# A graph network of five SAGE convolutions: TensorE's step order, and the weight preparation beside the edge tables

### What is the reference?

```python
def _sage_conv(x, src, dst, Wl, b, Wr):            # the form of all five
    agg = segment_sum(x[src], dst, N)
    cnt = segment_sum(ones(E), dst, N)
    return (agg / maximum(cnt, 1.0)[:, None]) @ Wl + b + x @ Wr

h  = relu(_sage_conv(x, ...W1))                    # a1: 128 -> 128, weights transposed
x  = _layernorm(x + _sage_conv(h, ...W2))          # a2: 128 -> 128, weights transposed
g  = relu(_sage_conv(x, ...V1))                    # b1: 128 -> 256
g  = relu(_sage_conv(g, ...V2))                    # b2: 256 -> 256
x  = _layernorm(x + _sage_conv(g, ...V3))          # b3: 256 -> 128
```

### What does the change do?

The block of the weights is gone. Its loads, transposes and copies are made in the block of the edge tables: the loads stand on SyncE's queue behind the first seven edge loads, the ten other edge loads are issued by ScalarE, TensorE's transposes stand ahead of its first matmul there, ScalarE makes the copies and high parts, VectorE the low parts. In both kinds of pass TensorE's step is in another order.

```diff
@@ edge_tables
+        weights.scratch(c)
@@ block.sync
-            sp.wait_ge(s_fill.sem, 5)
+            sp.wait_ge(s_fill.sem, 3)
             for tile, shift in ((d_here, 0), (d_prev, -1), (d_next, 1)):
                 scan_layout(tile, shift)
-            for tile, arr in ((r_src, src1), (r_dst, dst1)):
...
+            weights.loads(sp)
             sp.wait_ge(s_v.sem, K_REC)
+        @block.scalar
+        def _(act):
+            act.wait_ge(s_fill.sem, 5)
+            for tile, arr in ((r_src, src1), (r_dst, dst1)):
...
+            weights.copies(act)
@@ block.vector
+            weights.clears(v)
             v.wait_ge(s_load.sem, 16 * N_LOADS)
...
+            weights.low_parts(v)
             v.wait_ge(s_rec.sem, 16 * (1 + RB))
@@ block.tensor
+            weights.turns(pe)
             pe.wait_ge(s_v.sem, 6)
@@ narrow_pass and wide_pass, TensorE
             def step(g, p):
...
-                if g is not None:
-                    at = places(g)
-                    if not is_last(g) and flat is None:
-                        turn_nodes(g.plus(1))
-                    multiply(g, at, 0)
+                if g is not None and not is_last(g) and flat is None:
+                    turn_nodes(g.plus(1))
                 q = turned_before(g, p)
                 if q is not None:
                     project(q)
                 if p is not None and not is_last(p):
                     turn_edges(p.plus(1))
                 if g is not None:
+                    at = places(g)
+                    multiply(g, at, 0)
                     multiply(g, at, 1)
@@ build
-        edge_tables(pr, src, dst)
+        edge_tables(pr, src, dst, convs)
         window_tables(pr)
-        weights(pr, convs)
```

More of the change, by code:

```diff
@@ L76, in _, with __init__, scratch, sides @@
             pool.wait_ge(s_ones.sem, 1)
-def edge_tables(pr, src, dst):
+class Weights:
+    def __init__(self, pr, convs):
+        self.pr, self.convs = pr, convs
+        for cv in convs:
+            n = cv["name"]
+            kt, fo = cv["w"], cv["f_out"]
+            cv["l32"] = pr.sb(pr.ctx, f"{n}_l32", [P, kt, fo])
+            cv["r2"] = pr.sb(pr.ctx, f"{n}_r2", [P, kt, 2, fo], F32R)
+            cv["r_hi"], cv["r_lo"] = cv["r2"][:, :, 0, :], cv["r2"][:, :, 1, :]
+            cv["bias"] = pr.sb(pr.ctx, f"{n}_bias", [P, fo])
+            cv["r32"] = pr.sb(pr.ctx, f"{n}_r32", [P, kt, fo])
+            if fo > P:
+                cv["l2"] = pr.sb(pr.ctx, f"{n}_l2", [P, kt, 2, fo], F32R)
+            else:
+                cv["bias_row"] = pr.sb(pr.ctx, f"{n}_bias_row", [P, T, P], F32R)
+    def scratch(self, c):
+        pr, convs = self.pr, self.convs
+        self.raws = pr.sb(c, "w_raw", [P, len(convs), 2, 512])
+        self.brows = pr.sb(c, "b_row", [2, len(convs), 256])
+        self.b_hi = pr.sb(c, "b_hi", [2, P], F32R)
+        self.b_lo = pr.sb(c, "b_lo", [2, P])
+        self.zero = pr.sb(c, "b_zero", [P, T, P])
+        self.some = pr.sb(c, "b_some", [2, P])
+        self.turned = pr.ps(c, "w_turned")
+        self.spread = [pr.ps(c, f"w_spread{i}") for i in range(2)]
+        self.s_in = [pr.counter(f"w_loaded{i}", 16) for i in range(len(convs))]
+        self.s_pe, self.s_out, self.s_mid = pr.counter("w_turned"), pr.counter("w_done"), pr.counter("w_mid")
+        self.s_zero = pr.counter("w_zero")
+    def sides(self, i):
+        cv = self.convs[i]
+        n = cv["w"] * cv["f_out"]
+        if not cv["turned"]:
+            return self.raws[:, i, 0, 0:n], self.raws[:, i, 1, 0:n]
+        return self.turned[:, 2 * i * P:(2 * i + 1) * P], self.turned[:, (2 * i + 1) * P:(2 * i + 2) * P]
+    def spread_bias(self, i):
+        fo = self.convs[i]["f_out"]
+        at = sum(cv["f_out"] for cv in self.convs[0:i])
+        return self.spread[at // 512][:, at % 512:at % 512 + fo]
+    def loads(self, sp):
+        for i, cv in enumerate(self.convs):
+            kt, fo = cv["w"], cv["f_out"]
+            raw, brow = self.raws[:, i, :, :], self.brows[:, i, :]
+            for m, key in enumerate(("Wl", "Wr")):
+                if cv["turned"]:
+                    sp.dma_start(raw[:, m, 0:P], cv[key]).then_inc(self.s_in[i].sem, 16)
+                else:
+                    sp.dma_start(raw[:, m, 0:kt * fo].rearrange("p (k n) -> p k n", k=kt),
+                                 cv[key].rearrange("(k p) n -> p k n", p=P)).then_inc(self.s_in[i].sem, 16)
+            for n in range(2):
+                sp.dma_start(brow[n:n + 1, 0:fo], cv["b"].rearrange("(a n) -> a n", a=1)).then_inc(self.s_in[i].sem, 16)
+    def turns(self, pe):
+        for i, cv in enumerate(self.convs):
+            pe.wait_ge(self.s_in[i].sem, 64)
+            if cv["turned"]:
+                for m in range(2):
+                    pe.transpose(self.sides(i)[m], self.raws[:, i, m, 0:P], self.pr.ident[:, :])
[4 more added lines that the diff above has]
+        act.wait_ge(self.s_pe.sem, len(self.convs))
+        for i, cv in enumerate(self.convs):
+            act.wait_ge(self.s_in[i].sem, 64)
+            left, right = [t.rearrange("p (k n) -> p k n", k=cv["w"]) for t in self.sides(i)]
+            act.activation(cv["l32"][:, :, :], left, ACT.Copy)
[3 more added lines that the diff above has]
+                act.activation(cv["l2"][:, :, 0, :], left, ACT.Copy)
+            else:
+                act.activation(cv["bias_row"][:, :, :], self.zero[:, :, :], ACT.Copy)
+            act.activation(cv["r2"][:, :, 0, :], right, ACT.Copy).then_inc(self.s_out.sem, 1)
+    def clears(self, v):
+        v.memset(self.some[:, :], 1.0)
+        v.memset(self.zero[:, :, :], 0.0).then_inc(self.s_zero.sem, 1)
+        v.wait_ge(self.s_zero.sem, 1)
+        v.tensor_copy(self.pr.two_rows[:, :], self.zero[:, 0, :]).then_inc(self.s_zero.sem, 1)
+        v.wait_ge(self.s_zero.sem, 2)
+        v.tensor_copy(self.pr.two_rows[0:2, :], self.some[:, :])
+    def low_parts(self, v):
+        done = 0
+        for i, cv in enumerate(self.convs):
+            v.wait_ge(self.s_out.sem, i + 1)
+            v.tensor_tensor(cv["r2"][:, :, 1, :], cv["r32"][:, :, :], cv["r2"][:, :, 0, :].bitcast(F32), ALU.subtract)
+            if "l2" in cv:
+                v.tensor_tensor(cv["l2"][:, :, 1, :], cv["l32"][:, :, :], cv["l2"][:, :, 0, :].bitcast(F32), ALU.subtract)
+                continue
+            brow = self.brows[:, i, 0:P]
+            v.tensor_copy(self.b_hi[:, :], brow).then_inc(self.s_mid.sem, 1)
+            v.wait_ge(self.s_mid.sem, done + 1)
+            v.tensor_tensor(self.b_lo[:, :], brow, self.b_hi[:, :].bitcast(F32), ALU.subtract).then_inc(self.s_mid.sem, 1)
+            v.wait_ge(self.s_mid.sem, done + 2)
+            v.tensor_scalar(self.b_lo[:, :], self.b_lo[:, :], self.pr.ident[0:2, 1:2], None,
+                            ALU.mult).then_inc(self.s_mid.sem, 1)
+            v.wait_ge(self.s_mid.sem, done + 3)
+            for n in range(T):
+                ins = v.scalar_tensor_tensor(out=cv["bias_row"][0:2, n, :], in0=self.b_hi[:, :].bitcast(F32),
+                                             scalar=self.pr.ident[0:2, 0:1], in1=self.b_lo[:, :],
+                                             op0=ALU.mult, op1=ALU.add)
+            ins.then_inc(self.s_mid.sem, 1)
+            v.wait_ge(self.s_mid.sem, done + 4)
+            done += 4
@@ L83, in edge_tables @@
+def edge_tables(pr, src, dst, convs):
     nc, E = pr.nc, pr.E
@@ L99, in edge_tables @@
     rec_view = rec_dram
+    weights = Weights(pr, convs)
     pr.dst_rows = pr.sb(pr.ctx, "dst_rows", [P, RB, P])
@@ L133, in edge_tables, with load @@
         n_loads = []
+        def load(eng, to, frm):
+            eng.dma_start(to, frm).then_inc(s_load.sem, 16)
+            n_loads.append(1)
         @block.sync
         def _(sp):
-            sp.wait_ge(s_fill.sem, 5)
-            def load(to, frm):
-                sp.dma_start(to, frm).then_inc(s_load.sem, 16)
-                n_loads.append(1)
+            sp.wait_ge(s_fill.sem, 3)
             def scan_layout(tile, shift):
@@ L146, in scan_layout @@
                 if shift < 0:
-                    load(tile[0:1, 1:C], dst1[0:C - 1].rearrange("(a n) -> a n", a=1))
+                    load(sp, tile[0:1, 1:C], dst1[0:C - 1].rearrange("(a n) -> a n", a=1))
                 a, b = lo, full
-                load(tile[a:b, :], dst1[a * C + shift:b * C + shift].rearrange("(p n) -> p n", n=C))
+                load(sp, tile[a:b, :], dst1[a * C + shift:b * C + shift].rearrange("(p n) -> p n", n=C))
                 left = rest - max(shift, 0)
-                load(tile[full:full + 1, 0:left],
+                load(sp, tile[full:full + 1, 0:left],
                      dst1[full * C + shift:full * C + shift + left].rearrange("(a n) -> a n", a=1))
@@ L169, in _ @@
                              ).then_inc(s_rec.sem, 16)
+        @block.scalar
+        def _(act):
+            act.wait_ge(s_fill.sem, 5)
+            for tile, arr in ((r_src, src1), (r_dst, dst1)):
+                for b in range(RB):
```

(15 more changed lines are left out.)

### Where does the old version spend its time?

The page is one execution under the profiler, slowest core; times in us unless marked ns, Lnnn a source line. Parts: engine busy times, 40 slices in busy tenths (PEclk is TensorE's granted clock), DMA queues, the critical chain, the costliest instruction groups (busy, mean ns, idle before and its releaser), DMA issues. The chain is left out here.

```text
span 5242.7 us, 154819 instructions
## 1 busy us (share of the span) xinstructions
PE 4833.5 (92%) x40438; PEld 4706.9 (90%) x40439; DVE 3546.8 (68%) x10023; ACT 2572.3 (49%) x7254; POOL 2600.9 (50%) x3137
## 2 busy tenths in 40 slices
PE   1678888899999799999989999999999899999999
PEld 0577777899999799999979999999999799999999
DVE  4466666577778699999956666666666455555556
ACT  0334444688888333443323333333333376676766
POOL 1666664666664544444333233223322466666664
PEclk9999999899999899999989999999999899999999
DMA  0466666687888566666655555555555577777776
GB/s 28 122 165 178 168 174 174 186 236 235 235 231 233 151 202 205 205 205 203 200 158 178 179 177 176 178 179 177 176 179 173 162 238 235 237 238 234 237 236 203
DMA packets 1247004, 1007.21 MB, mean 192 GB/s; under 512 B 69844, under 2 KB 1177713, under 8 KB 1246902
## 3 DMA queue, kind: packets, MB, share of 16 engines
q1 hardware_dynamic: 1171190, 825.23, 51.3%
q0 software_dynamic: 75712, 180.66, 11.8%
HBM read 645.48 MB, written 360.13 MB: 192 GB/s over the span
## 5 line engine op out<-in xcount | busy, mean ns | idle before, releaser
L1320 ACT ACTIVATE f_ring_b<-f_e_product_b,t_rec_all 128x256 f32 (+1 forms) x784 | 328.8, 471 | 901.9 <-PE f_e_product_b L1275 801.6
L1247 PE MATMUL f_product_b<-b_r_all,f_t_hi_b 128*128 128x256 f32 x2352 | 725.8, 309 | 5.3 <-issue 5.1
L1178 POOL TENSOR_TENSOR f_held_b<-ones_all 1x1 f32<-1x1 f32 x382 | 74.3, 195 | 1189.2 <-ACT f_e_idx_b L1300 1080.7
L1251 PE MATMUL f_product_b<-b_r_all,f_t_lo_b 128*128 128x256 f32 x2352 | 664.2, 282 | 0.0
L1249 PE MATMUL f_product_b<-b_r_all,f_t_hi_b 128*128 128x256 f32 x2352 | 662.3, 282 | 0.0
L938 DVE TENSOR_TENSOR m_onehot_a<-iota_all,t_win_all 128x512 fp32r<-128x512 f32 (+3 forms) x784 | 485.6, 620 | 247.0 <-PE m_product_a L814 165.1
L1315 ACT ACTIVATE f_t_hi_b<-f_turned_b 128x512 fp32r<-128x512 f32 x588 | 330.4, 597 | 603.7 <-PE f_turned_b L1219 320.4
L1254 PE MATMUL f_product_b<-f_ring_b,f_onehot_b 128*128 x3136 | 626.1, 280 | 0.0
L1355 DVE SCALAR_TENSOR_TENSOR f_t_lo_b<-f_turned_b,f_t_hi_b 128x512 fp32r<-128x512 f32 x588 | 387.5, 687 | 350.7 <-ACT f_t_hi_b L1315 340.9
L806 PE MATMUL m_product_a<-a_r_all,m_t_full_a 128*128 128x128 f32 x3136 | 592.9, 276 | 0.0
L938 DVE TENSOR_TENSOR m_onehot_b<-iota_all,t_win_all 128x512 f32<-128x512 f32 (+1 forms) x392 | 253.6, 648 | 496.5 <-PE m_product_b L814 496.4
(11 more groups left out here) (218 smaller groups left out, 13603.7 us busy)
## 6 DMA issues: line engine op xcount, KB each, us to landing
g<-f_rows_out_b SPq DMA_DIRECT2D x392, 512.0 KB
f_rows_in_b<-g SPq DMA_DIRECT2D x196, 512.0 KB
m_rows_in_b<-g SPq DMA_DIRECT2D x196, 512.0 KB
m_t_full_a<-in_x_flat_dram SPq DMA_DIRECT2D x196, 256.0 KB
h<-m_rows_out_a SPq DMA_DIRECT2D x196, 256.0 KB
m_rows_in_a<-h SPq DMA_DIRECT2D x196, 256.0 KB
m_res_in_a<-in_x_dram SPq DMA_DIRECT2D x196, 256.0 KB
x<-m_rows_out_a SPq DMA_DIRECT2D x196, 256.0 KB
```

The source lines that it names most:

```text
L1247: pe.matmul(to, t_hi[:, s, k, cols], cv["r2"][:, k, 0, :], start=(t % per == 0 and k == 0), stop=False, skip_group_check=True)
L1251: pe.matmul(to, t_lo[:, s, k, cols], cv["r2"][:, k, 0, :], start=False, stop=False, skip_group_check=True)
```

### How long did it take before?

| what | value |
|---|---|
| median of 3 runs | 5238.41 us (5232.15 to 5251.2) |
| the profiled execution: its own time | 5244.41 us |
| its span | 5242.7 us |
| mean granted TensorE clock | 0.983 |
| PE busy | 4833.5 us (92%) |
| DVE busy | 3546.8 us (68%) |
| POOL busy | 2600.9 us (50%) |
| ACT busy | 2572.3 us (49%) |
| 0 to 135 us: PE busy, ACT busy | 16.84 us, 0.00 us |
| 350 to 600 us (a1): PE busy, matmul records | 202.31 us, 1499 |

### What was predicted before the run?

The passes were taken as bound by TensorE's own order. From 5238 us, 33 us saved at the start and 90 us lost in a1 gave 5238 - 33 + 90 = 5295 us, range 5170 to 5400.

### What happened to the run time?

New time over old: 1.0535, so slower.

| | before | after |
|---|---|---|
| median | 5248.88 us | 5526.76 us |
| lowest and highest | 5232.15 to 5251.2 | 5520.23 to 5532.75 |
| runs | 8 | 8 |
| ratio after to before | | 1.0535, 95% interval 1.0522 to 1.0548 |
| span of the profiled execution | 5242.7 us | 5522.1 us |

The kernel became slower by 278 us.

The account below looks back on a forecast made before the run.

Parts of the forecast that it names:

- The start: Before the passes: weight work, bare from 106.57 to 139.2 us, moves beside the edge tables, saving 33 us, 0.6%.
- The edge lists on two queues: At the kernel's start: loading by two queues may bring the edge lists some 3 us earlier.
- Pass a1: TensorE's transposes of edge rows wait for ScalarE's copy, then the load: 0.7 us a group, 137 us, taken as 90.
- the relief of the ring waits: In a1: shorter waits for the ring give some time back, so 90 us is taken instead of 137.
- Pass b1: The same wait for the copy moves nearer in b1 but has more work ahead of it; counted as nothing.
- Pass a2: The same wait for the copy moves nearer in a2 but has more work ahead of it; counted as nothing.
- Pass b2: In b2 the steps are long enough for the wait for the copy; counted as nothing.
- The rival: In a1 edge work hides the 77.6 us; with 33 us saved, near 5150 us; faster by over 0.5%: chance 0.29.
- the 77.6 us of bare load: TensorE's standstill in a1 before the first half-product, up to 1.2 us at a time, read as the register load.

### Why was the prediction wrong?

The direction was right (slower, 5295 us forecast), the size was not: the kernel takes 5526.76 us against 5248.88, 5.35% more, and the range of 5170 to 5400 us does not hold it.

**The main cause** is TensorE's new step. The projection and the transposes of the edge rows stand ahead of both half-products in it, so they meet waits that the first half-product used to cover, and the register load stands right behind such a wait: from the transposes to the product it takes some 1.1 us in which TensorE does little else. It costs 169 us in pass a1 and 155 us in pass b1. With the weights' part of the change alone, and the old step, the kernel took 5208.93 us, ratio 0.9927 (0.9911 to 0.9944): the order costs some 318 us (5526.76 - 5208.93), and the start gives back part of it.

**The start: right.** The prediction held that moving the weights beside the edge tables saves 33 us net. With that part alone the first product of a1 came at 131.3 us instead of 164.6, 33.3 us earlier. In the changed kernel it came at 139.4, since the new order also lengthens the run-up to the first product by 8 us. The edge lists on two queues brought little: VectorE's first work on them began at 24.42 us instead of 25.71. The Trainium skill (Trainium Kernel Development and Optimization, Key Constraints) says that queues of several engines share the same 16 DMA engines and that issuing from several saves issue time only; the 1.3 us do not speak against it, but SyncE's loads also start earlier in this kernel, and no run takes the two queues alone.

**Pass a1: the mechanism right, the size cut away.** The prediction said that the transposes of the edge rows would meet ScalarE's copy, which stands behind the low part of the group just ended, that the load would stand bare behind that wait, and that this comes to 0.7 us a group or 137 us. It then took 90 us, for "the relief of the ring waits". That is the step that failed first: no row stood behind the 47 us. TensorE's waits for the ring in a1 of the kernel before came to 27.9 us in all:

```profile
PE m_e_product_a L825 <- DVE m_ring_a L972: 16.7, 14, 3.2
PE m_product_a L800 <- DVE m_ring_a L972: 11.2, 18, 1.2
```

The pass grew by 169.4 us, 0.86 us a group, so even the 137 us were too few. Nearly all of this is in the wait and the load: in one group read from the trace the signal of the group's end reached ScalarE 0.40 us after TensorE's record of it, where the group read before had shown 0.04, and the product began 1.09 us after the transposes. It began 2.42 us after the group's end, where the prediction had 2.0. When ScalarE copied the edge rows ahead of the low part, with TensorE's order left as changed, a1 fell from 945.9 to 757.0 us. When only the transposes of the edge rows went back between the half-products it fell to 770.2 us. When only the load went back to the head of the step it fell to 794.1 us. Each takes away nearly the whole loss, because wait and load stand one behind the other: parting them lets one run under the other.

**Pass b1: counted as nothing, and it was 155 us.** The prediction said that the wait moves nearer in b1 but has more work ahead of it, and gave it no term. It looked at the transposes and not at the projection ahead of them. That one needs the ring's low part, which VectorE makes last in its step, and VectorE was busy for 797 of 888 us in b1 before the change (90%). The projection now met it bare in 95 of 189 steps, and in just these the product was held up by the register load too, 0.90 us in the median; the late starts come to 81 and 86 us. The load stood behind the wait of the transposes for VectorE's low part of the edge rows, which follows the ring's low part: in all these steps it began 0.16 to 0.17 us after that one had ended. With only the load moved back to the head, b1 fell from 1073.5 to 956.3 us; with the transposes put back too and the projection alone left early, it stayed at 955.8 on another chip (918.5 before on the first). So about 117 us need the late load and about 38 us are the early projection's. With the load late but projection and transposes in their old places, b1 took 913.8 us. The late load alone costs nothing; it costs behind a wait. With the ring's low part made in mid-step on VectorE the wait for the ring went, but b1 lengthened to 1160 us: VectorE then waited for ScalarE (113.6 us in all), the load began 0.16 us after VectorE's low part of the edge rows had ended (the transposes ahead of it wait for that), and it took 1.61 us where it takes 0.59 us in b1 of before. So a wait need not show as idle time to hold the load back. Why the load itself takes longer there, and 0.90 us in the median in b1 of the changed kernel, is open.

**Pass a2: counted as nothing, 19.5 us.** Near enough. That it grew to 902.2 us with the load first and the edge work early, and to no such time (811.1) with the transposes back in the middle, suggests that it stands close to the same edge.

**Pass b2: counted as nothing, and it gained 32 us.** Here the steps are long enough, as the prediction said, but it did not see that the old place of the load cost something even where no idle time is listed. In the trace of before the load instruction, at the head of the step, took 1.01 us in the median of b2, after it 0.59. Before, six matmuls of the group's end took 0.86 us to the next work, after it 0.68. The timelines of before and of after:

```profile
3006.77 0.87 PE L1261 MATMUL f_product_b<-f_ring_b,f_onehot_b 128*128 x6
3007.63 1.09 PE L1219 MATMUL f_turned_b<-ident_all,f_rows_in_b 128*128 128x128 f32 x8
```

```profile
3400.91 0.84 PE L1292 MATMUL f_product_b<-f_ring_b,f_onehot_b 128*128 x6
3401.59 1.03 PE L1250 MATMUL f_turned_b<-ident_all,f_rows_in_b 128*128 128x128 f32 x8
```

The pass took 1420.6 us instead of 1452.3, and 1420.5 to 1423.7 us in each run with the load behind other work, but 1452.3 to 1464.1 us with it at the head.

**The rival was refuted.** It said that the edge work would hide the 77.6 us of bare load in a1 and end near 5150 us. The idle time of that name did go, but 148.5 us of waiting for the copy and 125.8 us before the product came in its stead.

### What carries over to other kernels?

An engine's step is judged by what each piece waits for, not by what it does: before a piece is moved up, look at who makes its input, how late in that engine's step, and what work stood between. In this kernel the register load was free where the instruction stream was ahead of TensorE's work and bare where a wait had just let the stream go on, even a wait that showed no idle time; so look for such a place, with work queued before the load and no wait in between. With the weights' part of the change, the old order and the load moved only behind the transposes of the nodes the kernel took 0.9892 of the time before (0.9927 with the weights' part alone). When one loss has two causes in series, taking either away gives back nearly all; do not add the two gains, nor discount a term that one traced group shows without a row for the discount.

### What did the runs show of the hardware?

- From the transposes before it to the product after it, a register load on TensorE's stream (eight numbers and what is worked out from them) took 1.09 us in a1 and 1.17 us in b1, when it stood behind a wait. In b2, behind twelve matmuls of projection and four transposes, no gap is seen (3403.89 for the transposes, 3404.24 for the product). The Trainium skill (Perfetto Trace Analysis, Sequencer Loop) has the sequencer push engine instructions into a queue, where they wait, and carry out control instructions itself. The free load in b2 agrees; by that rule alone the load in a1 could have run during the wait for the copy as well, and it did not: it began 0.155 us after the copy's end in the median of a1. There the measurement decides: the waits of this kernel hold up what stands behind them.
- The load instruction itself did not always take the same time. Its median was 0.59 us in b1 before the change, 0.90 us in b1 of the changed kernel, and 1.61 us in b1 when VectorE made the ring's low part in mid-step; in b2 it was 1.01 us before and 0.59 us in the changed kernel. What lengthens it is open.
- A product's end reached ScalarE 0.04 us after the modelled end in the group of before (402.70 to 402.74) and 0.40 us after it in the group of after (504.48 to 504.88); over a1 of the changed kernel the median is 0.41 us. In the first TensorE paused then, in the second more matmuls followed at once. That is not shown to be the reason: with the register load back at the head of the step TensorE paused for 0.32 us (500.82 to 501.14) and ScalarE still began only 0.39 us after the end (501.21). The ends are modelled, and the cause stays open.
